# A two-layer macaron block: the first tile of linear attention in another order, output weights in two transfers, sums one slot later, a values product in two parts, norms one by one

## The diff under test

1. In tile 0 of the linear attention TensorE does q1's projection after the third group of scores, and v0's before the last heads rather than after it; VectorE's order follows (mask before the features).
2. 7/8 of the output weights are loaded right behind the value weights; the last 1/8, which would land on memory still in use, stays where the whole transfer was.
3. In f = 0 and f = 1 the first weight sums of the next group (pair 0) are made in the last slot of the quad instead of slots 1 and 2 (or 2 and 3).
4. In the softmax attention the values product of tile 13 goes to two other banks and is done in two parts: 20 matmuls behind the scores of tile 14, 12 behind those of tile 15. The sum of a row's exponentials is split from the addition to the residual.
5. At the start each tile is normalized right behind its own statistics, and the first weight chunk is asked for only when the first tile of x is there.

```diff
@@ linear attention, TensorE @@
-            e.wait_ge(S["w_o"], 16)
+            e.wait_ge(S["w_o"], 32)
...
             proj("q0", t + 1)
             state(t, 0)
-            proj("q1", t + 1)
+            if t:
+                proj("q1", t + 1)
             heads(t, 1)
             scores(t, 2)
             if t:
                 wo("o0", t - 1)
+            else:
+                proj("q1", t + 1)
             state(t, 1)
             if t:
                 wo("o1", t - 1)
+            else:
+                proj("v0", t + 1)
             heads(t, 2)
-            proj("v0", t + 1)
+            if t:
+                proj("v0", t + 1)
@@ softmax attention, TensorE @@
+    def pv_bank(i, half):
+        return (P6, P7)[half][:, 0:512] if i in (13, 15) else P2[:, half * 512:half * 512 + 512]
...
-            if i and c < 3:
-                if i >= 2:
-                    e.wait_ge(S["v_r1"], i - 1)
+            if i == 14:
+                pv(13, 0, 10)
+            elif i == 15:
+                pv(13, 10, 16)
+            elif i and c < 3:
                 pv(i - 1)
@@ VectorE, sums beside the first quads (f = 1, then f = 0) @@
-            for k, j in ((), ((0, 4), (1, 0)), ((1, 1),), ())[slot]:
+            for k, j in ((), ((0, 4),), (), ((1, 0), (1, 1)))[slot]:
...
-            if slot < 2:
-                for j in ((1,), (2, 3, 4))[slot]:
-                    dve_w(e, f, 0, 2, j)
-            else:
-                dve_w(e, f, 1, 0, slot - 2)
+            for k, j in (((0, 1),), ((0, 2), (0, 3), (0, 4)), (), ((1, 0), (1, 1)))[slot]:
+                dve_w(e, f, k, 2 - 2 * k, j)
@@ VectorE, the start @@
                 dve_stats(e, i)
-                if i:
-                    dve_apply(e, i - 1)
-            dve_apply(e, 3)
+                dve_apply(e, i)
@@ VectorE, softmax attention @@
+            if i:
+                pvsum(i - 1)
+            if i == 14:
+                continue
...
+            if i == 15:
+                pvres(13)
+                e.wait_ge(S["v_r1"], 14)
+                dve_stats(e, 93)
+                dve_apply(e, 93)
@@ GpSimd @@
-            if f == 0 and h:
-                e.wait_ge(SX[h + 1], 16)
+            if f == 0:
+                e.wait_ge(SX[h + 1 if h else 0], 16)
...
                 pool_weight(e, WV, "wv", "w_v")
+                pool_weight(e, WO, "wo", "w_o", 0, 7)
...
-        pool_weight(e, WO, "wo", "w_o")
+        pool_weight(e, WO, "wo", "w_o", 7, 8)
```

More of the change, by code:

```diff
@@ L804, in pe_l1, with pv @@
         m.then_inc(S["p_r"], 1)
-        def pv(i):
-            e.wait_ge(S["d_pt"], 16 * (i + 1))
-            for sc in range(16):
+        def pv(i, a=0, b=16):
+            if a == 0:
+                if i >= 1:
+                    e.wait_ge(S["v_r1"], i - 1 if i > 13 else i)
+                e.wait_ge(S["d_pt"], 16 * (i + 1))
+            for sc in range(a, b):
                 for half in range(2):
-                    m = e.matmul(P2[:, half * 512:half * 512 + 512], u(PTB[i % 2] + sc * 128, 128),
+                    m = e.matmul(pv_bank(i, half), u(PTB[i % 2] + sc * 128, 128),
                                  u(VT + sc * 1024 + half * 512, 512),
                                  start=sc == 0, stop=sc == 15)
-            m.then_inc(S["p_pv"], 1)
+            if b == 16:
+                m.then_inc(S["p_pv"], 1)
         for i in range(NTL):
@@ L842, in pe_l1 @@
         pe_up(e, RUNS[2][0])
-        e.wait_ge(S["v_r1"], 15)
         pv(15)
@@ L1077, in act_l1 @@
                              accum_out=sm(C_SU + (i % 2) * 4 + b)).then_inc(S["a_p"], 1)
-            if i:
+            if i == 15:
+                act_rs(e, 93)
+            if i and i != 14:
                 act_rs(e, 80 + i - 1)
@@ L1426, in dve_beside_unit @@
         if f == 0:
+            if un == 2:
+                dve_apply(e, 6)
             if un <= 2:
@@ L1430, in dve_beside_unit @@
             if un == 2:
-                dve_apply(e, 6)
                 dve_apply(e, 7)
@@ L1632, in dve_l0 @@
             mn("q0", t + 1)
[L1633 to L1639, removed]
+            if t:
+                fin("q0", t + 1)
+                den(t, 1)
+                mn("q1", t + 1)
+                mask(t, 2)
+                rec(t, 1)
+                norm(t, 1)
+                fin("q1", t + 1)
+            else:
+                den(t, 1)
+                mask(t, 2)
+                rec(t, 1)
+                fin("q0", t + 1)
+                norm(t, 1)
+                mn("q1", t + 1)
+                fin("q1", t + 1)
             sadd(t, 1)
@@ L1698, in dve_l1, with pvsum @@
         e.wait_ge(S["v_rt"], 1)
-        def pvres(i):
+        def pvsum(i):
             q = i % 2
@@ L1706, in pvres @@
             e.reciprocal(sm(C_RL + q), sm(C_L + q)).then_inc(S["v_rl"], 1)
+        def pvres(i):
+            q = i % 2
             e.wait_ge(S["v_rl"], i + 1)
             e.wait_ge(S["p_pv"], i + 1)
+            if i in (13, 15):
+                for half in range(2):
+                    rt = R[:, i * D + half * 512:i * D + half * 512 + 512]
+                    m = e.scalar_tensor_tensor(rt, pv_bank(i, half), sm(C_RL + q), rt,
+                                               op0=ALU.mult, op1=ALU.add)
+                m.then_inc(S["v_r1"], 1)
+                return
             rt = R[:, i * D:i * D + D]
@@ L1744, in dve_l1 @@
         e.wait_ge(S["a_p"], 64)
+        pvsum(15)
         pvres(15)
```

## The computation

```python
def ffn(x, wg, wu, wd):                     # DIM 1024, HIDDEN 3072, int weights / 127
    return (silu(x @ wg.T) * (x @ wu.T)) @ wd.T
def linear_attention(x):                    # 16 heads of 64
    q, k = softplus(x @ Wq.T) + 1e-6, softplus(x @ Wk.T) + 1e-6
    v = x @ Wv.T
    # kv, z are running sums over the tokens of k v^T and of k
    return ((q . kv) / (q . z + 1e-6)) @ Wo.T
def softmax_attention(x):
    q, k, v = x @ Wq + bq, x @ Wk + bk, x @ Wv + bv
    return softmax(q @ k.T / sqrt(1024)) @ v

x = x + 0.5 * ffn(layernorm(x))             # f = 0
x = x + linear_attention(layernorm(x))
x = x + 0.5 * ffn(layernorm(x))             # f = 1
x = x + 0.5 * ffn(layernorm(x))             # f = 2, layer 1
x = x + softmax_attention(layernorm(x))
x = x + 0.5 * ffn(layernorm(x))             # f = 3
```

## The kernel as it stood

| what | value |
|---|---|
| median of 3 runs | 2510.13 us (2508.94 to 2511.95) |
| the profiled execution | 2509.01 us, span 2507.2 us (core 1, the slowest; cores 2500.2 to 2507.2) |
| TensorE busy | 2445.9 us, 98% of the span |
| VectorE, ScalarE, GpSimd busy | 1732.7, 829.5, 263.0 us |
| TensorE waiting for `DVE U L1120` (normalized tiles) | 20.0 us in 3 waits, the longest 15.8 |
| share of TensorE in the chain that ended last | 86% |

### Profiler output for the unedited kernel

One profiled execution on the slowest core, in us unless ns is written; L12 is line 12 of the kernel. 1 busy time (PEld: TensorE's weight loads), 2 busy tenths in 40 slices (PEclk: granted clock), 3 DMA queues, 4 the chain that ended last, 5 costly groups with the idle time before them and its releaser, 6 DMA issues.

```text
span 2507.2 us, 37382 instructions; the slowest of 8 cores (2500.2 to 2507.2 us)
## 1 busy us (share of the span) xinstructions
PE 2445.9 (98%) x12140; PEld 1115.0 (44%) x12140; DVE 1732.7 (69%) x2541; ACT 829.5 (33%) x1431; POOL 263.0 (10%) x210
## 2 busy tenths in 40 slices
PE   6999999989999999999999999999999999999998
PEld 3444444444444444444444444444544444444443
DVE  5777776667776787777877777672344446677776
ACT  4323333544443233334523333351121121233332
POOL 0002121000000012220001212100000000011212
PEclk9999999999999999999999999999999999999999
DMA  9233235753346222213423212470011372312213
GB/s 212 43 51 46 31 51 72 119 92 64 62 63 104 34 43 51 43 34 68 82 38 58 45 32 51 76 122 5 18 34 26 51 125 39 64 34 44 51 26 135
DMA packets 208458, 153.01 MB, mean 61 GB/s; under 512 B 175504, under 2 KB 175632, under 8 KB 208272
## 3 DMA queue, kind: packets, MB, share of 16 engines
q0 software_dynamic: 30128, 90.19, 22.2%
q1 hardware_dynamic: 178144, 60.45, 12.2%
HBM read 189.41 MB, written 8.39 MB: 79 GB/s over the span
## 4 chain that ended last, share of the span: by engine, by line
PE 86%; DVE 5%; issue 3%; DMA 2%; ACT 2%; SPq 0%; DVEq 0%; POOLq 0%; ACTq 0%; POOL 0%
PE P L406 39%; PE P L470 12%; PE P L524 9%; PE P L636 5%; PE P L822 4%; PE P L810 4%; PE P L787 2%; PE P L537 2%; PE P L651 2%; PE P L365 2%; PE P L374 2%; PE P L766 1%; DVE SS L1354 1%; DMA U<-gu_h 1%; DMA R<-x 1%
## 5 line engine op out<-in xcount | busy, mean ns | idle before, releaser
L406 PE MATMUL P<-XT,U 128*128 128x512 bf16 x2784 | 646.8, 379 | 0.9 <-DVE XT L1162 0.9
L406 PE MATMUL P<-U 128*128 128x512 bf16 x2088 | 495.8, 380 | 5.9 <-DVE U L1347 5.1
L406 PEld LDWEIGHTS P<-XT,U 128*128 128x128 bf16 x2784 | 272.5, 98 | 330.1 <-issue 2.2
L470 PE MATMUL P<-U 128*128 128x512 bf16 x1680 | 374.2, 379 | 10.2 <-DVE R L1389 5.2
L406 PEld LDWEIGHTS P<-U 128*128 128x128 bf16 x2088 | 199.9, 98 | 259.4 <-issue 35.4
L905 ACT ACTIVATE P<-P 128x512 f32<-128x512 f32 x254 | 147.8, 582 | 438.8 <-PE P L406 246.0
L470 PEld LDWEIGHTS P<-U 128*128 128x128 bf16 x1680 | 161.7, 98 | 216.3 <-issue 30.7
L1354 DVE TENSOR_TENSOR SS<-P,SS 128x1024 f32<-128x1024 f32 x174 | 212.5, 1223 | 57.7 <-PE P L406 57.5
L524 PE MATMUL P<-U 128*128 128x512 bf16 x1152 | 251.7, 379 | 0.0
L1780 POOL TENSOR_TENSOR R<-SS,R 128x1024 f32<-128x1024 f32 x80 | 188.0, 2350 | 360.9 <-DVE SS L1376 360.9
L1766 POOL DMA_DIRECT2D U<-gu_h x96 | 51.5, 539 | 1550.4 <-PE P L406 810.3
(11 more groups left out here) (109 smaller groups left out, 2320.2 us busy)
## 6 DMA issues: line engine op xcount, KB each, us to landing
U<-gu_h POOLq DMA_DIRECT2D x96, 512.0 KB, 7.1
U<-dn_h POOLq DMA_DIRECT2D x16, 1536.0 KB, 12.8
R<-x SPq DMA_DIRECT2D x16, 512.0 KB, 10.9
y<-R SPq DMA_DIRECT2D x14, 512.0 KB, 3.6
U<-wk_h POOLq DMA_DIRECT2D x2, 1024.0 KB, 10.8
U<-wq_h POOLq DMA_DIRECT2D x2, 1024.0 KB, 11.1
U<-wv_h POOLq DMA_DIRECT2D x1, 2048.0 KB, 23.5
U<-wo_h POOLq DMA_DIRECT2D x1, 2048.0 KB, 17.8
```

Source lines behind the costliest of these rows:

```text
L406: m = e.matmul(out, u(w0 + dc * 128, 128), mov(dc), start=start and dc == 0, stop=stop and dc == 3, skip_group_check=True)
L470: m = e.matmul(out, u(sta(p), 128), u(mov(p), 512), start=start and p == 0, stop=p == 2, skip_group_check=True)
```

## On the chip

The kernel needs nearly the same time, 0.26% more.

| | before | changed |
|---|---|---|
| median of 12 runs | 2509.95 us | 2517.45 us |
| ratio, 95% interval | 1 | 1.0026 (1.0017 to 1.0036) |
| profiled execution | 2509.01 us | 2514.86 us |
| span of its slowest core | 2507.2 us (core 1) | 2513.1 us (core 7) |
| mean span of its 8 cores | 2502.7 us | 2507.9 us |

The kernel became 0.26% slower, some 6.5 us, where 2497 us was forecast. In some executions, of either kernel, the cores of one die run some per cent longer at a lower clock; the medians include a few of these, the ratios leave them out, and where the profiled execution was one only the other die's cores are read.

A forecast was written before the change was run, and what follows sets the result against it. TensorE was taken as busy almost throughout, so only its waits could be won back: 4.6 + 2.8 + 4 + 2, about 13 us of 2510.1, giving 2497 us, range 2490 to 2504 us.

The forecast's parts named there:

- a new wait of up to 3.5 us in front of the first scores: Linear attention's tile 0: the early output weights fall on its own K and Q transposes and may delay TensorE.
- a net gain of 4 us in the linear attention's first tile: Mask and transposed-Q waits with slow stretches, some 7.4 us: mask hidden, Q quicker, less a possible new wait; 4 us counted.
- The strongest case to the other side: Early output weights delay tile 0's transposes 5 us, later first chunk starts TensorE 4 us later; 7 us gains outweighed, 2512 us.
- The 2.45 us wait for a mask: Linear attention's first tile: TensorE's 2.45 us wait for a mask would be hidden by the new order.
- The sums one slot later: f = 1's second quad: sums in the last slot remove TensorE's 3.11 us wait and slow matmuls, 3.1 + 1.5, about 4.6 us.
- the rule that each wait costs twice: TensorE throughout: after a wait eight matmuls take 3.34 us instead of 1.89 us, about 1.45 us more.
- The values product in two parts: Behind softmax attention's last scores: twelve matmuls of tile 13 fill a 2.13 us wait; 2.1 + 1.6 less 0.9, about 2.8 us.
- The start: Kernel start: x landing sooner moves the whole chain of weight chunk and tile transfers by some 2 us.
- 9.4 us besides the first tile: The forecast gains outside linear attention's first tile: 4.6 us for sums, 2.8 us for the values product, 2 us at the start.

## Afterwards

### Why the prediction was wrong

**The main cause.** The early load of the output weights costs about 11 us, since it slows transposes of normalized tiles whose buffer ScalarE needs. With it alone put into the kernel before, the time rose by 0.46% (2518.71 against 2508.36 us); with it alone taken out of the changed kernel, the time went from 0.26% above before to 0.18% below it (2505.93 us). With 4 of 8 blocks early in place of 7 the kernel was level with before (0.9998). The load keeps the DMA engines busy from 465 to 500 us, and a transpose of a normalized tile that lands in 3.2 us otherwise took 26.0 us (23.5 to 26.0 us on the eight cores). ScalarE waits 10.03 us for the buffer that this transpose reads, and TensorE 10.15 us for the bank behind ScalarE and VectorE.

**The step that failed.** The prediction let the early load fall on tile 0's own K and Q transposes alone, with a new wait of up to 3.5 us in front of the first scores, and counted a net gain of 4 us in the linear attention's first tile. TensorE didn't wait for those two: K's was asked for at 499.9 us (at 482.1 us in the kernel before), since SyncE's queue stood behind the transposes of normalized tiles, and Q's at 507.6 us; by then the load had landed, and each took 3.1 us. The transposes of normalized tiles, two of which were in flight while the load ran, had no term at all. They set when a buffer comes free. ScalarE does the normalized tiles and the exponentials of the features in one order of program, so one late transpose holds both, and TensorE waited 10.15 us (9.0 us on the mean of the cores) some 7 us ahead of the first scores. The size was short as well: 3.5 us came from a transpose of 7.89 us beside the old load, and beside the longer load one took 26.0 us. The strongest case to the other side named this load, with a hold-up of 5 us: the cause was near, but it held the wrong transposes and half the time.

The Trainium skill, "DMA: Bandwidth & Descriptors", section "Issuing engines are not separate DMA queues", says that transfers asked for by the scalar, sync and gpsimd engines all run on the same 16 DMA engines and interleave. The traces agree: the transposes are on SyncE's queue, the load on GpSimd's, and the first slows with the second.

**The first tile's new order.** The 2.45 us wait for a mask did go, as forecast, but a wait of 2.20 us for VectorE's sum of the state came in its place, since VectorE has the features of Q ahead of that sum, and they wait for ScalarE. From the first scores to the first output product the mean of the cores fell by 1.5 us with the output weights put back (by 0.8 us with the start put back as well), and by 2.3 us in the changed kernel, where the transposed Q of tile 1 is no longer late. So the 4 us counted for this tile were too many even without the wait before it.

**The sums one slot later.** The mechanism was right and the size off: 4.6 us were counted, and the stage from the last output product to the softmax attention gained 1.9 us on the mean of the cores (944.6 to 945.7 us in the four kernels that have it, 946.5 and 946.2 us in the two that don't). The 3.11 us wait was read on core 1, the slowest. On the other seven the same wait was 0.69 to 2.45 us, 1.6 us on the mean of all eight, and on six of the eight the matmuls behind it weren't slow at all. So the rule that each wait costs twice, with 1.45 us of slow matmuls behind it, doesn't hold on most cores.

**The values product in two parts.** About 2.8 us were forecast, and from the first scores to the last values product the cores gained 2.9 us on the mean (266.1 to 266.8 us in the four kernels that have it, 269.7 and 268.1 us in the two that don't, so between 1.3 and 3.6 us). The wait for transposed tiles behind the last scores fell from 2.13 to 0.32 us on core 7, and the slow matmuls behind it went. The mechanism was right; that the two sizes agree so closely is in part luck, since in the kernel before the wait was 1.8 us on the mean of the cores and the matmuls behind it were slow on only four of the eight.

**The start.** A gain of 2 us was counted. With the start alone put back (beside the output weights) the ratio to the kernel before was 0.998 in place of 0.9982: no difference. TensorE has its first tile 6 to 8 us sooner, and waits some 3 us for the weight chunk that is now asked for later, and longer for the tiles behind. The step behind the 2 us was that x lands sooner and moves the whole start. That failed: the second to fourth tile landed 1.4 to 3.5 us sooner, but the fifth to eighth 1.9 to 7.0 us later.

**The sum.** Without the load the change gains about 4.5 us (0.18% of 2508 us), where the prediction had 9.4 us besides the first tile; with the load's 11 us it loses 6.5 us.

**How the two queues share the engines.** In the kernel with the early load, core 7, the load's queue (the first line) and the transposes' queue moved these packets from 480 to 498 us:

```profile
q0 software_dynamic: 780, 2.89, 95.5%
q1 hardware_dynamic: 781, 0.20, 8.8%
```

In the kernel before, from 476 to 480 us beside the value weights:

```profile
q0 software_dynamic: 160, 0.64, 94.4%
q1 hardware_dynamic: 176, 0.05, 8.2%
```

The queues take turns, one packet each. A load packet (4 KB or 3.5 KB) takes 0.35 us of an engine and a transpose packet (256 bytes) 0.03 us, so nearly all the time goes to the load, and the transposes move 43 packets per us. One transpose by itself moves 1056 packets; at that rate it needs about 24 us (an estimate from these counts), and what is left of it moves when the load has landed. That is why the wait grew with the length of the early load. With load packets of a quarter of the length the turns were again one to one (936 to 937 packets in 6 us), the transposes moved 156 packets per us, and ScalarE didn't wait.

The Trainium skill, "DMA: Bandwidth & Descriptors", section "Queues, rings and completion order", says that each engine takes turns between queues packet by packet. The traces agree, with 780 to 781.

**What stays open.** The first packet of the late transpose moved only 4.5 us after it was asked for; why isn't shown. Nor is there a time for the early load in short packets that come without gaps, so whether that would turn the early load into a gain isn't known.

### What to carry to other kernels

Moving a large load to where it lands sooner moves it onto other traffic: list every small transfer that is in flight in its new place, and follow each to all that waits for its buffer, not only to what reads its result. An engine that works in one fixed order turns one late buffer into a stop of everything behind it. Where a load and small transfers share the engines packet by packet, the length of the load's packets sets how fast the small ones move. And a wait read on one core can be far above the others' (3.11 us here, against a mean of 1.6 us): price it on the mean of the cores.

### What the runs showed that was not expected

A DMA transpose of one 128x1024 tile of 2-byte elements, 3.0 to 3.3 us by itself, took 12.7 us beside the end of a load of 2 MB (landed size) and 26.0 us beside one of 3.75 MB on another queue; two asked for 4.7 us apart (474.1 and 478.8 us) landed within 1 us of each other, at about 500 us.

Not every wait slowed the matmuls behind it: in f = 1's quad eight matmuls took 1.89 us behind waits of 0.69 to 1.77 us, 2.76 us behind one of 2.45 us and 3.34 us behind one of 3.11 us. Busy time, granted clock (the third number from the end), DMA share and GB/s around the 10 us wait of the changed kernel, core 7:

```profile
475.00:490.00 15.00, 15.00 (x72) 6.81 (x70) 11.56 (x20) 9.92 (x24) 0.00 (x0) 1.00 1.04 157
490.00:500.00 10.00, 5.46 (x25) 2.14 (x23) 0.73 (x2) 0.09 (x1) 0.00 (x0) 0.91 1.09 188
500.00:515.00 15.00, 9.28 (x41) 3.92 (x42) 11.56 (x20) 8.20 (x16) 1.09 (x2) 0.72 0.76 144
```

The granted clock is 1.00 of full speed up to the wait and 0.72 on the mean of the stretch in which TensorE starts again.
